# Last batch of an attention and expert kernel: scores up to 42 tiles ahead, routing three slots earlier, a third bank for the last probability tiles

**Profile.** The page is one execution under the profiler, slowest core; times in us unless marked ns, Lnnn a source line. Parts: engine busy times, 40 slices in busy tenths (PEclk is TensorE's granted clock), DMA queues, the critical chain, the costliest instruction groups (busy, mean ns, idle before and its releaser), DMA issues.

```text
span 832.9 us, 14576 instructions
## 1 busy us (share of the span) xinstructions
PE 799.5 (96%) x4764; PEld 465.4 (56%) x4764; DVE 582.7 (70%) x1384; ACT 486.8 (58%) x1096; POOL 331.5 (40%) x528
## 2 busy tenths in 40 slices
PE   7899999999999999999999998999999999999994
PEld 3433334433433433433434332599999999999993
DVE  3898888888888788788788799464884444444432
ACT  3376767867867767767767767644343444334341
POOL 3212214414414414514514313464654554555532
PEclk9999999999999999999999999999999999999998
DMA  5423122222322222222222226877565665666620
GB/s 156 114 69 96 52 78 78 103 75 79 103 78 77 100 81 78 95 79 83 77 72 83 78 106 257 318 294 229 215 228 212 212 210 210 220 226 225 226 80 1
DMA packets 62083, 113.45 MB, mean 136 GB/s; under 512 B 9711, under 2 KB 48371, under 8 KB 55987
## 3 DMA queue, kind: packets, MB, share of 16 engines
q1 hardware_dynamic: 56729, 97.83, 35.5%
q0 software_dynamic: 4992, 14.43, 4.6%
q10 hardware_dynamic: 288, 0.26, 0.1%
HBM read 74.34 MB, written 13.50 MB: 105 GB/s over the span
## 4 chain that ended last, share of the span: by engine, by line
PE 86%; DVE 6%; ACT 3%; issue 1%; SPq 1%; DMA 1%; POOL 0%; POOLq 0%; DVEq 0%; ACTq 0%
PE value_bank L552 13%; PE score_bank L538 12%; PE keyed_bank L545 11%; PE keyed_bank L779 9%; PE value_bank L789 8%; PE score_bank L779 8%; PE misc L789 8%; PE misc L491 6%; PE misc L500 3%; DVE row_max L1105 3%; ACT store L942 2%; PE misc L510 2%; PE score_bank L769 1%; PE misc L486 1%; PE misc L516 1%
## 5 line engine op out<-in xcount | busy, mean ns | idle before, releaser
L1105 DVE TENSOR_REDUCE row_max<-score_bank 128x1 f32<-128x512 f32 x512 | 335.0, 680 | 76.7 <-PE score_bank L538 73.8
L942 ACT ACTIVATE store<-keyed_bank 128x512 f32<-128x512 f32 x512 | 292.8, 599 | 135.7 <-PE keyed_bank L545 132.6
L538 PE MATMUL score_bank<-store 96*128 96x512 bf16 x512 | 194.6, 384 | 6.5 <-DVE row_max L1105 3.8
L545 PE MATMUL keyed_bank<-store 99*128 99x512 bf16 x512 | 193.8, 381 | 5.9 <-ACT store L942 4.6
L538 PEld LDWEIGHTS score_bank<-store 96*128 96x128 bf16 x512 | 49.4, 97 | 155.9 <-DVE row_max L1105 115.5
L552 PE MATMUL value_bank<-store,values 128*32 128x512 f32 x992 | 132.1, 605 | 0.1
L545 PEld LDWEIGHTS keyed_bank<-store 99*128 99x128 bf16 x512 | 49.5, 98 | 90.0 <-ACT store L942 61.2
L994 ACT ACTIVATE store<-keyed_bank,wqkv_room 128x128 f32<-128x128 f32 x160 | 45.6, 368 | 77.0 <-PE keyed_bank L779 77.0
L994 ACT ACTIVATE store<-score_bank,wqkv_room 128x128 f32<-128x128 f32 x152 | 43.3, 368 | 77.2 <-PE score_bank L779 77.2
L1528 POOL TENSOR_TENSOR parts<-rest,parts 128x512 bf16<-128x512 f32 x32 | 37.0, 1157 | 101.8 <-ACT parts L905 100.6
L789 PE MATMUL value_bank<-store 128*128 x320 | 72.4, 379 | 0.0
(11 more groups left out here) (186 smaller groups left out, 999.1 us busy)
## 6 DMA issues: line engine op xcount, KB each, us to landing
store<-w1t SPq DMA_DIRECT2D x26, 1024.0 KB, 4.9
store<-parts SPq DMA_DIRECT2D x190, 128.0 KB, 2.4
values<-w1t SPq DMA_DIRECT2D x13, 1024.0 KB, 4.8
rows_dram<-rows SPq DMA_DIRECT2D x8, 1024.0 KB, 4.5
store<-w2t SPq DMA_DIRECT2D x8, 1024.0 KB, 7.6
wqkv_room<-pack SPq DMA_DIRECT2D x39, 134.0 KB, 4.7
x_in<-x SPq DMA_DIRECT2D x8, 512.0 KB, 3.8
x_res<-x SPq DMA_DIRECT2D x8, 512.0 KB, 3.8
```

What stands on the lines that cost most here:

```text
L538: nc.tensor.matmul(score_bank[bank][:], QS[0:STACK, par, head, t * P:(t + 1) * P], KS[0:STACK, par, head, :], start=True, stop=True).then_ ...
L545: nc.tensor.matmul(keyed_bank[i % 2][:], KS[0:FULL, par, head, t * P:(t + 1) * P], QS[0:FULL, par, head, :], start=True, stop=True).then_i ...
L942: nc.scalar.activation(probs[:, g % 2, j, c, :], keyed_bank[i % 2][:], ACT.Exp).then_inc(s_exp, 1)
L1105: nc.vector.reduce_max(row_max[:, k, i:i + 1], score_bank[score_place(i)[0]][:], AX).then_inc(s_rowmax, 1)
```

**Timings so far.**

| | value |
|---|---|
| time, median of 3 runs | 836.25 us (834.0 to 837.1) |
| the profiled execution: its own time, its span | 834.67 us, 832.9 us |
| granted TensorE clock, mean | 0.994 of full speed |
| PE (TensorE) busy | 799.5 us, 96% |
| DVE (VectorE) busy | 582.7 us, 70% |
| ACT (ScalarE) busy | 486.8 us, 58% |
| POOL (GpSimd) busy | 331.5 us, 40% |
| chain that ended last, by engine | PE 86%, DVE 6%, ACT 3%, issue 1% |

**Task.**

```python
# x: 8 batches x 512 tokens x 256, 16 heads of 16
x = x + layernorm(attention(layernorm(x)))       # scores, softmax, weighted sum of values
feats = x.reshape(4096, 256)
expert = argmax(feats @ centroids.T, axis=1)     # one of 8 experts for each token
alpha = sigmoid(sum(feats_n * centroids[expert]))
y = expert_ffn[expert](feats_n)                  # layernorm, 256 -> 1024, relu, -> 256, + residual
x = x + layernorm(alpha * y + (1 - alpha) * feats_n)
# feats_n: the layernormed x goes through the expert part
```

**Modification.** Four things are done. Scores run further ahead: from tile 32 of the seventh batch the lead grows by one tile in three, up to ten more, so the lead is 42 tiles in the last batch, and its score tiles end at tile 22 of 64 instead of tile 32. The maxima of groups 2 and 3 of the last batch are transposed earlier. The routing on VectorE moves from slots 8 to 13 up to slots 5 to 10, and with it the collecting matmul from slot 13 to tile 2 of slot 10. From tile 26 of the last batch on, `score_bank[2]` is a third bank in turn for the keyed tiles; TensorE waits once for the last row maximum there. Two copies of transposed features go from ScalarE to VectorE, the statistics of the first two gathered blocks go into slots 13 to 15, and the transpose of the first one goes between the last value matmuls.

```diff
+GROW_FROM, GROW = 64 * (BATCHES - 2) + 32, 10
+WIDE_FROM = 64 * (BATCHES - 1) + 26
 def scored(at):
-    return min(16 * UNITS, at + LEAD + min(32 - LEAD, at // TILES))
+    extra = min(GROW, max(0, at - GROW_FROM) // 3)
+    return min(16 * UNITS, at + LEAD + min(32 - LEAD, at // TILES) + extra)
...
+        def keyed_place(tile_no):
+            past = tile_no - WIDE_FROM
+            if past < 0:
+                return keyed_bank[tile_no % 2], 2
+            return (keyed_bank[0], keyed_bank[1], score_bank[2])[past % 3], 2 if past < 2 else 3
...
         def pe_keyed(pe, tile_no, i, par, group):
-            wait(pe, s_exp, tile_no - 1)
-            nc.tensor.matmul(keyed_bank[i % 2][:], KS[0:FULL, par, head, t * P:(t + 1) * P],
+            bank, back = keyed_place(tile_no)
+            if tile_no == WIDE_FROM:
+                pe.wait_ge(s_rowmax, 16 * UNITS)
+            wait(pe, s_exp, tile_no - back + 1)
+            nc.tensor.matmul(bank[:], KS[0:FULL, par, head, t * P:(t + 1) * P],
...
             if at == (4, 0) and last:
-                pe.wait_ge(s_attn, 4 * b - 1)
+                pe.wait_ge(s_mrest, 4 * b + 3)
                 pe_totals(pe, 0, misc[0])
-            if at == (5, 1):
-                if last:
-                    pe.wait_ge(s_counts, 2)
-                else:
-                    pe.wait_ge(s_rest, 4 * (b + 1) + 2)
+            if at == (2, 2) and last:
+                pe.wait_ge(s_attn, 4 * b - 1)
+                pe_max_job(pe, b, 2, 0)
+            if at == (5, 1) and not last:
+                pe.wait_ge(s_rest, 4 * (b + 1) + 2)
                 pe_max_job(pe, b, 2, 0)
-            if at == (8, 0) and last:
-                pe.wait_ge(s_mrest, 4 * b + 3)
+            if at == (6, 1) and last:
+                pe.wait_ge(s_counts, 2)
                 pe_max_job(pe, b, 3, 0)
-            if at == (13, 0) and last:
+            if at == (10, 2) and last:
                 pe_found(pe, 0, score_bank[1])
...
             for t in range(TILES):
                 pe.wait_ge(s_exp, 16 * UNITS - TILES + t + 1)
                 done = pe_values_sum(t, 1, 1, 3, last_bank)
+                if t == 1:
+                    pe_tok_t(pe, 0)
             done.then_inc(s_pv, 1)
-            pe_tok_t(pe, 0)
...
-                if at in ((14, 1), (14, 3)):
+                if at in ((14, 1), (14, 3)) and not last:
                     act_feats_t(act, b - 1, c // 2)
...
+            if last and at in ((14, 1), (14, 3)):
+                dve_feats_t(dve, b - 1, c // 2)
+            if last and at in ((13, 3), (14, 0)):
+                dve_features(dve, (c + 1) % 4)
+            if last and at in ((14, 3), (15, 0)):
+                dve_tok(dve, (c + 1) % 4)
...
-            if at == (8, 1):
+            if at == (5, 3):
                 dve_full(dve)
+            if at == (6, 0):
                 dve_places(dve)
-            if at == (8, 2):
+            if at == (6, 1):
...
                 dve_slots(dve, 0)
                 dve_slot_eq(dve, 0)
-            if at == (8, 3):
+            if at == (6, 3):
...
                 dve_experts(dve, 0, full_end)
-            if at == (10, 2):
+            if at == (7, 1):
                 dve_hot(dve, 0)
...
-            if at in ((11, 0), (11, 1), (11, 2), (12, 0)):
-                i = ((11, 0), (11, 1), (11, 2), (12, 0)).index(at)
+            if at in ((7, 3), (8, 0), (8, 2), (9, 0)):
+                i = ((7, 3), (8, 0), (8, 2), (9, 0)).index(at)
                 dve_place_hot(0, range(6 * i, 6 * i + 6))
...
-            if at == (13, 1):
+            if at == (10, 3):
                 dve_found(dve, 0, score_bank[1])
...
-            for n in range(2):
-                dve_features(dve, n)
-                dve_tok(dve, n)
```

More of the change, by code:

```diff
@@ L941, in act_slot @@
                 act.wait_ge(s_keyed, 16 * u + i + 1)
-                nc.scalar.activation(probs[:, g % 2, j, c, :], keyed_bank[i % 2][:], ACT.Exp).then_inc(s_exp, 1)
+                nc.scalar.activation(probs[:, g % 2, j, c, :], keyed_place(16 * u + i)[0][:], ACT.Exp).then_inc(s_exp, 1)
                 act_jobs(act, b, par, s, c, first, last)
@@ L1112, in dve_max_tile, with dve_feats_t @@
             dve_rowmax(dve, tile_no, i, v % 2)
+        def dve_feats_t(dve, b, c):
+            dve.wait_ge(s_fT_ps, 2 * b + c + 1)
+            nc.vector.tensor_copy(featsT[:, c, :], misc[1 - c][:]).then_inc(s_fT, 1)
         def dve_slot(dve, b, par, s, first=False, last=False):
@@ L1123, in dve_between @@
             at = (s, c)
-            if last and at == (8, 1):
+            if last and at == (2, 3):
+                dve_max_part(dve, 4 * b + 2, 0, 0)
+            if last and at == (3, 0):
+                dve_max_rest(dve, 4 * b + 2, 0, 0)
+            if last and at == (6, 2):
                 dve_max_part(dve, 4 * b + 3, 1, 0)
                 dve_max_rest(dve, 4 * b + 3, 1, 0)
-            if last:
-                dve_early(dve, at)
+            if last and at in ((14, 1), (14, 3)):
[4 more added lines that the diff above has]
+                dve_tok(dve, (c + 1) % 4)
             if first and at == (2, 2):
@@ L1132, in dve_between @@
                 dve_max_rest(dve, 1, 1, 0)
-            if at in MAX_AT and not (last and s > 8) and not (first and s == 1):
+            if at in MAX_AT and not (last and s > 4) and not (first and s == 1):
                 g = s // 4
                 dve_max_part(dve, 4 * b + g + 1, (g + 1) % 2, MAX_BANK[g])
-            if at in MAX_REST_AT and not (last and s > 8) and not (first and s == 1):
+            if at in MAX_REST_AT and not (last and s > 4) and not (first and s == 1):
                 g = s // 4
@@ L1165, in dve_between @@
                     dve_moments(dve, 0, b + 2, s_xst, s_xmom)
+            if last:
+                dve_early(dve, at)
         V = nc.vector
@@ L1309, in dve_early @@
                 dve_slot_eq(dve, 0)
-            if at == (8, 3):
+            if at == (6, 3):
                 step(dve, V.tensor_scalar(taken[:], slot_f[:, SPAN[0]], float(EARLY_SLOTS), None, ALU.is_lt))
                 dve_experts(dve, 0, full_end)
-            if at == (10, 2):
+            if at == (7, 1):
                 dve_hot(dve, 0)
-            if at == (10, 3):
+            if at == (7, 2):
                 V.tensor_scalar(slot_hot[0][:, :, 0, :], slot_hot[0][:, :, 2, :], cst[:, C_PART:C_PART + 1], None,
                                 ALU.mult).then_inc(s_hot_part, 1)
-            if at in ((11, 0), (11, 1), (11, 2), (12, 0)):
-                i = ((11, 0), (11, 1), (11, 2), (12, 0)).index(at)
+            if at in ((7, 3), (8, 0), (8, 2), (9, 0)):
+                i = ((7, 3), (8, 0), (8, 2), (9, 0)).index(at)
                 dve_place_hot(0, range(6 * i, 6 * i + 6))
@@ L1581, in pool_batch @@
             pool_max_parts(pool, 4 * b + 2, 0)
+            if last:
+                pool_max_parts(pool, 4 * b + 3, 1)
             if not first:
@@ L1589, in pool_batch @@
                 pool_residual(pool, b - 1)
-            pool_max_parts(pool, 4 * b + 3, 1)
+            if not last:
+                pool_max_parts(pool, 4 * b + 3, 1)
             if last:
```

**Estimate beforehand.** Without scores, neither TensorE nor ScalarE was taken as full, two keyed banks not covering 1.06 us of value matmuls. 6 + 0.5 - 3 - 1.5 = 2 us saved gave 834.3 us, range 829.0 to 838.0.

**Outcome.** The edit hardly moved the run time (+0.26%).

The changed kernel takes 837.83 us (median of 14 runs, 835.6 to 840.42), the kernel before on the same chip 836.13 us. The ratio, taken from all runs and not from the two medians, is 1.0026 with a 95% interval of 1.0015 to 1.0038: about 2.2 us slower. The 14 times of the changed kernel lie wider apart than those before (834.0 to 837.1 us): seven of them are at 838.01 us or above. The profiled execution took 836.53 us, with a span of 834.7 us, so it is one of the lower seven.

A forecast was written before the change was run, and what follows sets the result against it.

The forecast's parts named there:

- four terms: Third bank about 6 us gained, experts' passage 0.5 gained, moved scores 3 lost, waiting for routing 1.5 lost: 2 us saved.
- the passage to the experts: Between the last value matmuls and the experts: some 0.5 us saved; the expert part, full on TensorE, only shifts.
- the moved scores: Ten score tiles moved to where TensorE is full: 0.68 us each on VectorE, 0.25 to 0.35 on TensorE, about 3 us longer.
- stay as they are: The first 22 tiles of the last batch were to be unchanged.
- TensorE will wait 1 to 2 us: Last batch: VectorE's routing still needs some 15 us while the tiles between shrink to about 13; TensorE waits for it.
- The third bank, with no scores: Last batch's slots without scores: 3.33 us each falls to 2.7 us; nine and a half slots gain about 6 us.
- The strongest way to the other side: VectorE overfull in the seventh batch, each moved score costing its whole 0.68 us, routing holding TensorE 4 us: 840 us.

**Why the prediction was wrong.**

The prediction was 834.3 us, 2 us faster, from four terms: 6 us gained by a third bank and the missing scores, 0.5 us at the passage to the experts, 3 us lost to the scores that move up, 1.5 us lost where TensorE waits for the routing. The kernel became 2.2 us slower (ratio 1.0026, 1.0015 to 1.0038). Its 837.83 us lie inside the stated range of 829.0 to 838.0 us, and "within 0.5%" had the largest chance, 0.59; the direction was wrong.

The main cause of the outcome: the routing chain (routing on VectorE, collecting matmul, gather, statistics of the gathered blocks) holds the slots that were to become faster; a hold is a place where TensorE stops for that chain, directly or through ScalarE. In the changed kernel the stretch from slot 5 of the last batch to its last group (the value matmuls behind the last tile) takes 35.32 us, against 35.16 us before. It takes 31.19 us with attention statistics ahead of the routing, the collecting matmul five tiles later and the gathered blocks' statistics behind the last tile, and that kernel is about 3.4 us faster than the changed one (ratios to the kernel before 0.9985, 0.9974 to 0.9996, and 1.0026). So the change's gain was there, 3.97 us in that stretch, and was held back whole.

With that run the four terms can be measured, one profiled execution of each kernel: 3.97 us gained instead of 6, 0.51 at the passage instead of 0.5, 2.35 us lost to the moved scores instead of 3, 4.13 us lost to the holds (35.32 less 31.19) instead of 1.5, and 0.20 us in slots 0 to 5, which were to stay as they are. Together that is 2.20 us lost where 2 us were to be gained. The wait for the routing is the largest error, 2.6 us; the gain is the next, 2.0 us.

Point by point:

- "TensorE will wait 1 to 2 us" for the routing: this is the step that failed, in size and in place. The prediction saw that routing takes as long as before while the tiles between pass faster, and looked at one meeting point, the collecting matmul. There are three. The first that bit was another: VectorE made the moments of the attention rows at 505.16 us, between routing steps; ScalarE, which takes its program in order, stood 2.36 us for the scale made of them; TensorE idled 1.95 us for the exponentials behind, and its granted clock fell from 1.00 to 0.50 from 511 to 518 us. Slots 8 to 12 lost 3.97 us by it. With the statistics ahead of the routing, or with the idle filled by unused matmuls, that stretch took 2.2 us less and the kernel no less: the ratio to the kernel before stayed at 1.0031 and 1.0023. In the first of these the collecting matmul (2.96 us instead of 1.29) and the gather, on which VectorE stands ahead of copies that TensorE needs (TensorE waited 1.78 us), took the time instead; in the second the gather alone (1.77 us), beside a fall of the clock at 493 us in its profiled execution.
- The third bank, with no scores, at 2.7 us a slot and 6 us in all: the mechanism was right, the size was not. Undisturbed slots do take 2.4 us, but slots with more work take up to 4.6 us, so that from slot 5 to slot 15 a slot took 2.98 us on average with the holds out of the way, against 3.37 us before. And the gain was priced from the slots alone. Put alone into the kernel before, from tile 36 on, the bank brought nothing (ratio 1.0001, 0.9992 to 1.0010): slots 8 to 12 won 1.08 us and the rest lost 1.09 us, where TensorE waits for VectorE. With the holds out of the way it is worth 2.6 to 3.0 us (837.46 us without it, 834.86 us with it; ratios 1.0021 and 0.9985).
- The moved scores, "about 3 us": right, a little too dear. They cost 2.34 us up to the last batch in every kernel that has them, 0.23 us a tile, though VectorE was 9.65 us busy of 10. Alone in the kernel before they cost 0.8 us in all (ratio 1.0010), since the slots that lose their scores give some back.
- The first 22 tiles of the last batch "stay as they are": slots 0 to 5 took 18.09 instead of 17.89 us. The passage to the experts: 0.51 us saved, as forecast.
- The strongest way to the other side was named as an overfull VectorE and a hold of 4 us, 840 us. The hold came in that size, the overfull VectorE did not.

What stays open: the three edits that took the holds away were tried together, and only the first of them also alone, so how the 3.4 us divide among them is not known. Seven of the changed kernel's 14 runs took 838.01 to 840.42 us; where they lose more than the profiled one is not known, and it is not the clock alone, since 840.05 and 840.42 us came with a mean granted clock of 0.992. Nor is it known why TensorE's clock fell at 493 us in two profiled executions after a wait of 0.86 us, and not in others after the same wait.

**What to carry to other kernels.**

A faster slot brings every other engine's deadline nearer: before a buffer is added, list what the other engines must have done at each meeting point, and compare with their own busy time, since a chain that was full kept its time here although TensorE was faster. When work is moved up on an engine that runs in order, look at what now stands behind it and who waits for that, also through a third engine. And if taking one wait away changes the trace but not the time, don't drop the cause: look for the next hold behind it, and take them all away in one run before judging.

**What the hardware showed.**

In the changed kernel TensorE's clock fell after TensorE had idled 1.95 us at a stretch (busy 1.33 of 2 us at 506 to 508 us, 0.00 of 1 us at 508 to 509 us, clock at half from 511 us on), and in the run with eight unused matmuls of 1.89 us in that gap it stayed at full. It fell behind a wait of 1.78 us in front of the expert scores in the run with the statistics first, and not behind one of 1.77 us at the same place in the run with the gap filled. In the run with the gap filled and in the one without holds it fell at 493 us, behind a wait of 0.86 us that four other profiled executions, the changed kernel's among them, had without a fall (windows of the run without holds, columns as above):

```profile
490.00:492.00 2.00, 1.08 (x4) 0.13 (x2) 1.95 (x4) 1.22 (x3) 0.42 (x1) 1.00 0.63 248
492.00:494.00 2.00, 1.86 (x9) 1.04 (x9) 1.98 (x4) 1.06 (x2) 0.00 (x0) 0.71 0.72 209
494.00:496.00 2.00, 2.00 (x13) 0.85 (x11) 0.65 (x3) 0.60 (x1) 0.00 (x0) 0.50 0.98 410
```

VectorE's one-hot tiles came every 166 ns in the kernel before (24 in 3.98 us) and every 282 ns on average in the changed one (18 in 5.07 us), where GpSimd made four additions of rows beside them; the median of one is 245 ns in both, the longest 246 and 799 ns. With the statistics first one operation of VectorE, 0.34 us in the kernel before, took 0.86 us and ended 0.16 us behind GpSimd's addition (timeline of that kernel):

```profile
507.71 0.73 POOL L1576 TENSOR_TENSOR rows<-rows,x_res 128x256 f32<-128x256 f32 x1 [0.83 <-ACT rows L885]
507.74 0.86 DVE L1351 TENSOR_SCALAR parts<-parts,cst 128x408 bf16<-128x408 bf16 x1
```

The Trainium skill, "SBUF — State Buffer", section "Who interferes with whom", says that VectorE in a two-port mode, which `tensor_scalar` can enter, and GpSimd share one pair of ports, and that the one that issues later is blocked for the other's whole instruction. The trace agrees in these two rows; no run here was made to test it.
